# One more pair of column tiles split in each row block, with a shorter load ring and a longer ring of split parts

## The chip, the cores and the metric

The kernel runs on one core of one Trainium2 chip. The metric is the device time of one execution in microseconds (us). TensorE (PE in the profile) does the matrix products, VectorE (DVE) and ScalarE (ACT) the elementwise work, GpSimd (POOL) a few small operations and some transfers, and SyncE (SP) issues most transfers (DMA).

## The reference, cut to what matters

A graph layer is followed by a routed feed-forward layer, all in float32, over N = 4096 rows of width 128:

```
x_t     = logmap0(h)                 # h: a matrix-vector step of the layernormed x, 4096 x 128
support = adj @ x_t                  # adj: 4096 x 4096
x       = x + relu and maps of support, row by row (norms, tanh, ...)
x       = x + FFN(layernorm(x))      # 64 groups of 64 rows, each with one of 16 experts
```

The product `adj @ x_t` is the part that the change touches. It reads 64 MB of `adj`.

## The kernel before, in words

**Blocks, tiles and halves.** The 4096 rows of `support` are worked off in 8 row blocks of 512 (`BLOCKS`). For one block, PE sums 32 products into one PSUM bank: tile t multiplies 128 columns of `adj` (128 x 512, moving) by the 128 x 128 tile t of x_t. Four tiles are a chunk `c` (0 to 7), two tiles are a *half* (`SUBS = 2` halves in a chunk); a half of `adj` is 128 x 1024 float32, 512 KB, and one transfer.

**Two ways to multiply.** A *native* tile is one float32 matmul (lines 1259 and 1268), which shows as two records. A *split* tile is three matmuls in the format fp32r (lines 1280 to 1282): ACT copies a half to `adj_hi`, rounded to fp32r (`split_hi`, line 569), DVE subtracts to get the rest, `adj_lo` (`split_lo`, line 993), and PE adds up hi x hi, lo x hi and hi x lo. `xt_hi` and `xt_lo` are the same for x_t and are made once, in block 0. Block 0 is native throughout. In blocks 1 to 7 chunks 0 to 6 (14 halves, 28 tiles) are split, and chunk 7 (4 tiles) is native.

**Rings.** SP loads halves into `raw`, a ring of `RING` = 7 units; a unit comes free when DVE has made the lo part (`lo_made`, lines 391 to 396), in block 0 when PE has used it. The native chunk has its own buffer `last` (1 MB). The hi and lo parts lie in a ring of `PART` = 4 halves: ACT waits before it writes half h until PE has used half h - 4 (`half_used`, line 568).

**Order beside the split.** Each engine runs its program in order, and the work on the rows of earlier blocks is put behind fixed chunks. In block b:

- ACT, after the halves of chunk 1: `support(b-1)` copies the finished bank (waits for `native_used`); after chunk 2: `squares(b-1)` (waits for PE's transposes), after chunk 3: `relu_squares`, after chunk 4: two copies of block b-2, after chunk 6: a tanh.
- DVE, after chunk 2: `normalise(b-2)`, after 4: the norms' floor (`post` step 0), after 5: the gains (`post` step 1, lines 1038 to 1044), after 6: `post` steps 2 and 3 (residual sum, statistics, variance; lines 695, 1051 to 1064; here called the *row stage*).
- PE, after chunk 0: `rows_of_block` (four transposes, line 1229), after chunk 2 eight transposes (lines 1237, 1244).
- POOL takes the power -0.5 of the norms (line 465) and of the variance (line 471).

DVE's loop, and the two calls that matter here:

```
for c in range(CHUNKS):
    if c < SPLIT:
        split_lo(b, par, c)
...
    if c == DVE_X2_AT:            # 6
        post(b - 1, 1 - par, 2)
        post(b - 1, 1 - par, 3)
```

After block 7 comes a tail: the last rows are finished, `h0` is made from 36 matmuls (line 1311), and 40 slots of expert layers run (lines 1343 to 1363).

Of the kernel before, what the change touches and what calls it, by code (L numbers as in the profile page):

```python
# [29 lines left out]
P = 128  # L30
# [8 lines left out]
CHUNKS = KT // CK  # L39
CW = CK * ROWS  # L40
SUBS = 2
PART = 4
SW = CW // SUBS
SK = CK // SUBS
SPLIT = CHUNKS - 1
HALVES = SPLIT * SUBS
RING = HALVES // 2

LAYERS, EXPERTS = 2, 16
E1 = EXPERTS + 1  # L50
# [43 lines left out]
def build(nc, x, x_t, adj_t, w, bias, route, wi_t, bi, wr_t, ws_t, wo_t, bo, x2t_dram, out_t):  # L94
    with ExitStack() as ctx:
# [9 lines left out]


        xm = sb("xm", [P, KT, D])
        raw = sb("raw", [P, RING * SW + CW])


        weff = sb("weff", [P, LAYERS * KH, E1, HB])
# [3 lines left out]
        wo_sb = sb("wo_sb", [P, KH, D])  # L115
        bo_col = sb("bo_col", [P, 1])
        b_col = sb("b_col", [P, 1])
        b_bc = sb("b_bc", [P, D])
        ident = sb("ident", [P, P])
        ones = sb("ones", [P, P])  # L120
        work = sb("work", [P, 2, 512])
        sq = sb("sq", [P, 2, 512])
        rl = sb("rl", [P, 512])
        xr = sb("xr", [P, 2, TILES, D])
# [45 lines left out]
        with ExitStack() as split:  # L170
            def sb_split(name, shape):
                return split.enter_context(nc.sbuf_tensor(name, shape, F32R))

            adj_lo = sb_split("adj_lo", [P, PART, SW])
            adj_hi = sb_split("adj_hi", [P, PART, SW])
            xt_hi = sb_split("xt_hi", [P, SPLIT * CK, D])
            xt_lo = sb_split("xt_lo", [P, SPLIT * CK, D])
        x2t = sb("x2t", [P, N])
        f_w = [sb(f"f_w{n}", [P, LAYERS * KH * HB]) for n in range(4)]
        f_h0 = [sb(f"f_h0_{n}", [P, HID]) for n in range(4)]  # L180

        xnt = xm[:, :, :].rearrange("p t d -> p (t d)")


        TRASH = GROUPS

        h0 = raw[:, 0:KH * N].rearrange("p (k n) -> p k n", k=KH)
        f_h1 = [work[:, 0, n * HID:(n + 1) * HID] for n in range(2)]
        f_h2 = [work[:, 1, n * HID:(n + 1) * HID] for n in range(2)]
        f_o = [rl[:, n * P:(n + 1) * P] for n in range(4)]  # L190
# [125 lines left out]
                skip_runtime_bounds_check_because=BOUNDED)[1]  # L316

        unit = [raw[:, r * SW:(r + 1) * SW] for r in range(RING)]
        last = raw[:, RING * SW:RING * SW + CW]

        def part_of(par, half):

            return ((1 - par) * (HALVES % PART) + half) % PART

        def unit_full(b, half):
            return (2 * b + half // RING + 1) * 16

        def h0_at(n):

# [18 lines left out]
        def _(sp):  # L348
# [27 lines left out]

            for r in range(RING):
                sp.dma_start(unit[r], adj_t[0, :, r * SW:(r + 1) * SW]).then_inc(unit_loaded[r], 16)
            sp.dma_start(last, adj_t[0, :, SPLIT * CW:]).then_inc(last_loaded, 16)

            def load_experts(lk):
                sp.dma_start(weff[:, lk, 0:EXPERTS, :], wr_t[:, lk, :, :]).then_inc(wr_loaded[lk], 16)
# [3 lines left out]
            def load_block(b, par):  # L386
                for h in range(HALVES):
                    if isinstance(b, int) and b == 0 and h < RING:
                        continue

                    if isinstance(b, int) and b * HALVES + h - RING < HALVES:
                        sp.wait_ge(first_used, b * HALVES + h - RING + 1)
                    else:
                        sp.wait_ge(lo_made, (b - 1) * HALVES + h - RING + 1)
                    sp.dma_start(unit[h % RING], adj_t[bass.ds(b, 1), :, h * SW:(h + 1) * SW].rearrange("a p n -> (a p) n")
                                 ).then_inc(unit_loaded[h % RING], 16)
                    if isinstance(b, int) and b == 0 and h == RING + 1:
                        load_experts(1)
                if not (isinstance(b, int) and b == 0):
                    sp.wait_ge(native_used, b)  # L400
                    sp.dma_start(last, adj_t[bass.ds(b, 1), :, SPLIT * CW:].rearrange("a p n -> (a p) n")
                                 ).then_inc(last_loaded, 16)
            blocks(sp, load_block)
            load_experts(2)
# [99 lines left out]
        def _(act):  # L504
# [58 lines left out]
                    nc.scalar.activation(xm[:, t, :], xm[:, t, :], ACT.Copy, scale=row[20][:, t:t + 1]).then_inc(mx_scaled, 1)  # L563

            def split_hi(b, par, c):
                for h in range(c * SUBS, (c + 1) * SUBS):
                    act.wait_ge(unit_loaded[h % RING], unit_full(b, h))
                    wait(act, half_used, (b - 1) * HALVES + h - PART + 1)
                    nc.scalar.activation(adj_hi[:, part_of(par, h), :], unit[h % RING], ACT.Copy).then_inc(hi_made, 1)  # L569

            def hi_quad(g):
                act.wait_ge(xt_sum, 4 * g + 4)
                nc.scalar.activation(xt_hi[:, 4 * g:4 * g + 4, :], xm[:, 4 * g:4 * g + 4, :], ACT.Copy).then_inc(xt_hi_made, 1)

            def support(b, par):
                act.wait_ge(native_used, b + 1)
# [32 lines left out]
            def block_step(b, par):  # L609
                if isinstance(b, int) and b == 0:  # L610
                    act.wait_ge(gains_ready[0], 1)
                    scale_quad(0)
                    scale_quad(1)
                    factor_tanh(1)
                    scale_quad(2)
                    mx_copy(6)
                    scale_quad(3)
                    mx_copy(7)
                    logs(1, 3)
                    for g in range(3):  # L620
                        hi_quad(g)
                    act.wait_ge(gains_ready[1], 1)
                    scale_quad(4)
                    hi_quad(3)
                    for g in range(4, SPLIT):
                        scale_quad(g + 1)
                        hi_quad(g)
                    return
                for c in range(CHUNKS):
                    if c < SPLIT:  # L630
                        split_hi(b, par, c)
                    if c == ACT_SUPPORT_AT:
                        support(b - 1, 1 - par)
                    if c == ACT_SQUARES_AT:
                        squares(b - 1, 1 - par)
                    if c == ACT_RELU_SQUARES_AT:
                        relu_squares(b - 1)
                    if c == ACT_FINAL_AT and not (isinstance(b, int) and b < 2):
# [51 lines left out]
        def _(dve):  # L690
# [296 lines left out]
                ins.then_inc(meta_ready, 1)  # L987

            def split_lo(b, par, c):
                for h in range(c * SUBS, (c + 1) * SUBS):  # L990
                    at = part_of(par, h)
                    dve.wait_ge(hi_made, (b - 1) * HALVES + h + 1)
                    V.tensor_tensor(adj_lo[:, at, :], unit[h % RING], adj_hi[:, at, :].bitcast(F32),  # L993
                                    ALU.subtract).then_inc(lo_made, 1)

            def rest_of_second_half(first):
# [12 lines left out]
                        next(beside[0], None)  # L1009

            def lo_quad(g):
                quad = slice(4 * g, 4 * g + 4)
                dve.wait_ge(xt_hi_made, g + 1)
                V.tensor_tensor(xt_lo[:, quad, :], xm[:, quad, :], xt_hi[:, quad, :].bitcast(F32),
                                ALU.subtract).then_inc(xt_ready, 1)
# [58 lines left out]
            def block_step(b, par):  # L1074
                if isinstance(b, int) and b == 0:

                    beside[0] = rest_of_second_half(beside[0])
                    for g in range(4):
                        sum_quad(g)
                    for _ in beside[0]:  # L1080
                        pass
                    beside[0] = tables()
                    sum_quad(4)
                    for g in range(SPLIT):
                        if g + 5 < QUADS:
                            sum_quad(g + 5)
                        lo_quad(g)
                        next(beside[0], None)
                    for _ in beside[0]:
                        pass  # L1090
                    dve.wait_ge(meta_ready, 1)

                    dve.wait_ge(xt_sum, KT)
                    return
                for c in range(CHUNKS):
                    if c < SPLIT:
                        split_lo(b, par, c)
                    if c == DVE_NORMALISE_AT and not (isinstance(b, int) and b < 2):
                        normalise(b - 2, par)
                    if c == DVE_MAX_AT:  # L1100
# [86 lines left out]
        def _(pe):  # L1187
# [59 lines left out]
            def block_step(b, par):  # L1247
                first = isinstance(b, int) and b == 0
                wait(pe, support_copied, b - 1)
                for c in range(CHUNKS):  # L1250
                    for k in range(CK):
                        t = c * CK + k
                        half, k_in = c * SUBS + k // SK, k % SK
                        if c == SPLIT:
                            if k == 0:
                                pe.wait_ge(last_loaded, b * 16 + 16)
                            if first:
                                pe.wait_ge(xt_sum, t + 1)
                            mm = T.matmul(bank[par][:, :], xm[:, t, :], last[:, k * ROWS:(k + 1) * ROWS],  # L1259
                                          start=False, stop=(t == KT - 1))  # L1260
                            if k == CK - 1:
                                mm.then_inc(native_used, 1)
                            continue
                        if first:
                            if k_in == 0:
                                pe.wait_ge(unit_loaded[half % RING], unit_full(0, half))
                            pe.wait_ge(xt_sum, t + 1)
                            mm = T.matmul(bank[par][:, :], xm[:, t, :], unit[half % RING][:, k_in * ROWS:(k_in + 1) * ROWS],  # L1268
                                          start=(t == 0), stop=False)
# [159 lines left out]
```

## Time and profile before

| what | value |
|---|---|
| three runs | 353.85, 354.69, 354.83 us, median 354.69 |
| profiled execution: its time, its span | 353.42 us, 351.8 us |
| mean granted TensorE clock | 0.976 of full speed |
| busy: PE, DVE, ACT, POOL | 322.6, 269.9, 233.7, 88.6 us |
| transfers | 88.77 MB, 252 GB/s over the span |

The span goes from the first to the last instruction; what lies around it in the profiled execution is 353.42 - 351.8 = 1.6 us. Line numbers are those of the kernel before. A PE record of a 512-column matmul lasts longer than the distance to the next one, as matmuls overlap; the distance from start to start is what one costs.

### The profile page before, as it was taken

The numbers are of one execution on the slowest core, as the hardware profiler recorded it, in microseconds if no ns is written. First come the engines' busy times: TensorE is split into PE (matmuls) and PEld (weight loads), VectorE is DVE, ScalarE is ACT, GpSimd is POOL, SyncE is SP. The second block draws the span as 40 slices with busy tenths as digits, with TensorE's granted clock in tenths as the row PEclk, the third lists the DMA queues.
The fourth block names the chain that finished last, engine by engine and source line by source line (L and its number), as shares of the span: only waits on it lengthen the run. The fifth ranks groups of instructions, "written<-read, shape, count | busy, mean of one in ns | idle before, by whom it ended". The sixth has DMA issues, their size and how long they took to land.

```text
span 351.8 us, 6949 instructions
## 1 busy us (share of the span) xinstructions
PE 322.6 (92%) x1737; PEld 256.3 (73%) x1737; DVE 269.9 (77%) x764; ACT 233.7 (66%) x569; POOL 88.6 (25%) x130
## 2 busy tenths in 40 slices
PE   1854969999999999999999999999879999999995
PEld 1753424587687786886877868864479999999995
DVE  3896798579989889898899898867267677777771
ACT  1695784397795895967949968717456666666663
POOL 2100000002722031032120320312164455555520
PEclk9976899999999999999999999999899999999999
DMA  6899798999999999999999999993001111111111
GB/s 202 320 381 419 272 395 284 299 347 364 358 331 379 407 326 409 371 370 406 322 338 413 398 402 375 355 421 126 0 6 33 30 27 29 30 30 30 30 32 30
DMA packets 33124, 88.77 MB, mean 252 GB/s; under 512 B 14544, under 2 KB 15056, under 8 KB 31440
## 3 DMA queue, kind: packets, MB, share of 16 engines
q1 hardware_dynamic: 31984, 84.87, 65.5%
q0 software_dynamic: 1120, 3.67, 3.0%
q8 instruction: 8, 0.13, 0.2%
q14 instruction: 12, 0.10, 0.1%
HBM read 84.33 MB, written 4.19 MB: 252 GB/s over the span
## 4 chain that ended last, share of the span: by engine, by line
PE 76%; DVE 9%; ACT 7%; issue 3%; POOL 2%; DMA 2%; POOLq 0%; SPq 0%; DVEq 0%; ACTq 0%
PE banks L1280 11%; PE banks L1282 11%; PE banks L1281 11%; PE banks L1343 10%; PE banks L1351 10%; PE banks L1259 8%; PE banks L1363 5%; PE banks L1268 3%; PE banks L1311 2%; DMA xt_in<-x_t 2%; ACT sq L516 1%; DVE xm L695 1%; DVE sc L695 1%; POOL ga L465 1%; ACT xm L563 1%
## 5 line engine op out<-in xcount | busy, mean ns | idle before, releaser
L993 DVE TENSOR_TENSOR adj_lo<-raw,adj_hi 128x1024 fp32r<-128x1024 f32 x98 | 116.5, 1227 | 19.8 <-ACT adj_hi L569 17.1
L569 ACT ACTIVATE adj_hi<-raw 128x1024 fp32r<-128x1024 f32 x98 | 102.5, 1065 | 36.5 <-DMA raw<-adj_t 20.9
L1280 PE MATMUL banks<-adj_hi,xt_hi 128*128 128x512 f32 x196 | 80.5, 411 | 0.4 <-DVE adj_lo L993 0.4
L675 ACT ACTIVATE work<-banks,f_w 128x128 f32<-128x128 f32 x160 | 54.5, 366 | 36.4 <-PE banks L1351 29.8
L1282 PE MATMUL banks<-adj_hi,xt_lo 128*128 128x512 f32 x196 | 76.5, 390 | 0.0
L1281 PE MATMUL banks<-adj_lo,xt_hi 128*128 128x512 f32 x196 | 76.3, 389 | 0.0
L1116 DVE TENSOR_TENSOR f_w<-weff,ws 128x1028 f32<-128x1028 f32 x40 | 49.2, 1233 | 22.9 <-ACT work L675 21.6
L497 POOL COPY f_h<-raw 128x128 f32 x80 | 44.2, 582 | 46.7 <-PE banks L1343 37.2
L1343 PE MATMUL banks<-f_h,f_w 128*128 128x128 f32 x320 | 42.4, 276 | 1.8 <-issue 1.4
L1280 PEld LDWEIGHTS banks<-adj_hi,xt_hi 128*128 128x128 f32 x196 | 36.8, 188 | 9.4 <-issue 1.9
L1281 PEld LDWEIGHTS banks<-adj_lo,xt_hi 128*128 128x128 f32 x196 | 36.9, 188 | 8.8 <-issue 1.7
L1282 PEld LDWEIGHTS banks<-adj_hi,xt_lo 128*128 128x128 f32 x196 | 36.8, 188 | 7.9
L1351 PE MATMUL banks<-work,f_w 128*128 128x128 f32 x320 | 42.4, 275 | 0.0
L1343 PEld LDWEIGHTS banks<-f_h,f_w 128*128 128x128 f32 x320 | 38.9, 192 | 2.3 <-issue 1.7
L1351 PEld LDWEIGHTS banks<-work,f_w 128*128 128x128 f32 x320 | 38.9, 192 | 0.2 <-ACT work L675 0.2
L465 POOL TENSOR_TENSOR ga<-ga,f_expo 128x8 f32<-128x8 f32 x8 | 14.2, 1773 | 69.2 <-DVE ga L1034 69.2
L1268 PE MATMUL banks<-raw,xm 128*128 128x512 f32 x56 | 26.5, 631 | 3.4 <-DVE xm L695 3.4
L1259 PE MATMUL banks<-raw,xm 128*128 128x512 f32 x64 | 28.8, 592 | 0.0
L471 POOL TENSOR_TENSOR rstd_b<-var_b,f_expo 128x4 f32<-128x4 f32 x8 | 13.1, 1632 | 53.3 <-DVE var_b L1064 53.3
L1363 PE MATMUL banks<-work,wo_sb 128*128 128x128 f32 x160 | 24.5, 276 | 0.5 <-ACT work L675 0.5
L1176 DVE SCALAR_TENSOR_TENSOR rl<-banks,bo_col,x2t 128x64 f32<-128x64 f32 x80 | 18.8, 277 | 6.2 <-PE banks L1363 6.2
L1268 PEld LDWEIGHTS banks<-raw,xm 128*128 128x128 f32 x56 | 10.9, 200 | 16.9 <-issue 15.0
(205 smaller groups left out, 355.2 us busy)
## 6 DMA issues: line engine op xcount, KB each, us to landing
raw<-adj_t SPq DMA_DIRECT2D x112, 512.0 KB, 7.2
weff<-wr_t SPq DMA_DIRECT2D x4, 2056.0 KB, 15.8
raw<-adj_t SPq DMA_DIRECT2D x8, 1024.0 KB, 8.2
out_t<-rl SPq DMA_DIRECT2D x80, 32.0 KB, 1.5
xm<-x SPq DMA_DIRECT2D x4, 512.0 KB, 6.6
xt_in<-x_t SPq DMA_DIRECT2D x4, 512.0 KB, 8.3
xr<-x POOLq DMA_DIRECT2D x8, 256.0 KB, 8.2
x2t_dram<-x2t_out POOLq DMA_DIRECT2D x6, 256.0 KB, 7.1
```

Source lines behind the costliest of these rows:

```text
L497: nc.gpsimd.tensor_copy(f_h0[q][:, :].rearrange("p (k g n) -> p k g n", k=KH, g=2)[:, :, g, :], h0[:, :, bass.ds(src[g], GR)]).then_inc(ga ...
L569: nc.scalar.activation(adj_hi[:, part_of(par, h), :], unit[h % RING], ACT.Copy).then_inc(hi_made, 1)
L675: nc.scalar.activation(dst[:, k * P:(k + 1) * P], bank[first + k][:, 0:P], ACT.Relu, bias=weights[:, at:at + 1]).then_inc(made, 1)
L993: V.tensor_tensor(adj_lo[:, at, :], unit[h % RING], adj_hi[:, at, :].bitcast(F32), ALU.subtract).then_inc(lo_made, 1)
L1116: V.tensor_tensor(f_w[q][:, :].rearrange("p (k n) -> p k n", n=HB), weff[:, :, bass.ds(e, 1), :].rearrange("p k a n -> p k (a n)"), ws[:, ...
L1259: mm = T.matmul(bank[par][:, :], xm[:, t, :], last[:, k * ROWS:(k + 1) * ROWS], start=False, stop=(t == KT - 1))
L1268: mm = T.matmul(bank[par][:, :], xm[:, t, :], unit[half % RING][:, k_in * ROWS:(k_in + 1) * ROWS], start=(t == 0), stop=False)
L1280: T.matmul(bank[par][:, :], xt_hi[:, t, :], hi, start=(t == 0), stop=False)
L1281: T.matmul(bank[par][:, :], xt_hi[:, t, :], lo, start=False, stop=False)
L1282: mm = T.matmul(bank[par][:, :], xt_lo[:, t, :], hi, start=False, stop=False)
L1343: mm = T.matmul(bank[L0_BANK + m][:, 0:P], weights(w, 0, k, m), h[:, k * P:(k + 1) * P], start=(k == 0), stop=(k == KH - 1))
L1351: mm = T.matmul(bank[L1_BANK + m][:, 0:P], weights(w, 1, k, m), h[:, k * P:(k + 1) * P], start=(k == 0), stop=(k == KH - 1))
```

## The change

In blocks 1 to 7, 15 halves (30 tiles) are split, and only the last two tiles are native. `raw` is a ring of six units that runs on over two blocks (30 halves are five rounds), `last` is one half (512 KB), and the parts ring has five places. `xt_hi` and `xt_lo` get 30 tiles. To make room, `ones` and the bias row `b_bc` lie in the second row of `work`, which is first written in block 2, and `h0`, which used to lie over `raw`, is a tensor of its own over the space of the split parts. Nothing is moved in the order of the work on the rows: half 14 is now chunk 7's only half on ACT and DVE, behind what stands after chunk 6.

```
-PART = 4
+PART = 5
-SPLIT = CHUNKS - 1
-HALVES = SPLIT * SUBS
-RING = HALVES // 2
+HALVES = CHUNKS * SUBS - 1
+SPLIT_TILES = HALVES * SK
+SPLIT_QUADS = (SPLIT_TILES + 3) // 4
+RING = 6
-        raw = sb("raw", [P, RING * SW + CW])
+        raw = sb("raw", [P, RING * SW + SW])
-        b_bc = sb("b_bc", [P, D])
-        ones = sb("ones", [P, P])
+        ones, b_bc = work[:, 1, 0:P], work[:, 1, P:P + D]
-            xt_hi = sb_split("xt_hi", [P, SPLIT * CK, D])
-            xt_lo = sb_split("xt_lo", [P, SPLIT * CK, D])
+            xt_hi = sb_split("xt_hi", [P, SPLIT_TILES, D])
+            xt_lo = sb_split("xt_lo", [P, SPLIT_TILES, D])
+        h0 = sb("h0", [P, KH, N])
-        h0 = raw[:, 0:KH * N].rearrange("p (k n) -> p k n", k=KH)
+        def halves_of(c):
+            return [h for h in range(c * SUBS, (c + 1) * SUBS) if h < HALVES]
-        def unit_full(b, half):
-            return (2 * b + half // RING + 1) * 16
+        def quad_of(g):
+            return slice(4 * g, min(4 * g + 4, SPLIT_TILES))
+        def unit_of(par, half):
+            return (par * HALVES + half) % RING
+        def unit_full(b, par, half):
+            return HALVES * 16 // RING * (b - par) + ((par * HALVES + half) // RING + 1) * 16
...
             def split_hi(b, par, c):
-                for h in range(c * SUBS, (c + 1) * SUBS):
-                    act.wait_ge(unit_loaded[h % RING], unit_full(b, h))
+                for h in halves_of(c):
+                    act.wait_ge(unit_loaded[unit_of(par, h)], unit_full(b, par, h))
...
                 for c in range(CHUNKS):
-                    if c < SPLIT:
-                        split_hi(b, par, c)
+                    split_hi(b, par, c)
...
             def split_lo(b, par, c):
-                for h in range(c * SUBS, (c + 1) * SUBS):
+                for h in halves_of(c):
...
                 for c in range(CHUNKS):
-                    if c < SPLIT:
-                        split_lo(b, par, c)
+                    split_lo(b, par, c)
...
-                        if c == SPLIT:
-                            if k == 0:
+                        if half == HALVES:
+                            if k_in == 0:
                                 pe.wait_ge(last_loaded, b * 16 + 16)
```

## Rows read from the trace of the kernel before

**Rows 1.** Windows by stage, one row block: busy us (and count) of each engine, clock, DMA

```profile
115.61:139.49 23.88, 23.88 (x106) 18.50 (x105) 20.72 (x41) 18.67 (x36) 4.06 (x4) 1.00 1.00 378
```

**Rows 2.** Chain of waits in order of time: start, us, what

```profile
112.18 3.43 PE banks L1259 x8
...
136.06 3.43 PE banks L1259 x8
```

**Rows 3.** Timeline of PE, block 3: start, us, line, what

```profile
118.21 0.60 PE L1229 MATMUL banks<-ident,work 128*128 128x128 f32 x4
...
134.54 0.39 PE L1280 MATMUL banks<-adj_hi,xt_hi 128*128 128x512 f32 x1
135.22 0.39 PE L1280 MATMUL banks<-adj_hi,xt_hi 128*128 128x512 f32 x1
135.90 3.60 PE L1259 MATMUL banks<-raw,xm 128*128 128x512 f32 x8
```

**Rows 4.** Timeline of DVE, block 3; in brackets idle time before, and its releaser

```profile
122.02 2.36 DVE L993 TENSOR_TENSOR adj_lo<-raw,adj_hi 128x1024 fp32r<-128x1024 f32 x2 [0.21 <-ACT adj_hi L569]
125.07 2.36 DVE L993 TENSOR_TENSOR adj_lo<-raw,adj_hi 128x1024 fp32r<-128x1024 f32 x2 [0.69 <-ACT adj_hi L569]
...
127.94 2.38 DVE L993 TENSOR_TENSOR adj_lo<-raw,adj_hi 128x1024 fp32r<-128x1024 f32 x2 [0.42 <-ACT adj_hi L569]
...
131.53 2.36 DVE L993 TENSOR_TENSOR adj_lo<-raw,adj_hi 128x1024 fp32r<-128x1024 f32 x2
133.80 0.15 DVE L695 SCALAR_TENSOR_TENSOR ga<-ga 128x4 f32<-128x4 f32 x1
...
136.47 0.17 DVE L1064 TENSOR_SCALAR var_b<-mv_b 128x4 f32<-128x4 f32 x1
137.05 1.22 DVE L993 TENSOR_TENSOR adj_lo<-raw,adj_hi 128x1024 fp32r<-128x1024 f32 x1 [0.41 <-issue]
```

**Rows 5.** Timeline of ACT, block 3

```profile
116.10 0.58 ACT L577 ACTIVATE work<-banks 128x512 f32<-128x512 f32 x1
117.10 1.06 ACT L569 ACTIVATE adj_hi<-raw 128x1024 fp32r<-128x1024 f32 x1 [0.42 <-PE banks L1282]
118.47 1.06 ACT L569 ACTIVATE adj_hi<-raw 128x1024 fp32r<-128x1024 f32 x1 [0.30 <-PE banks L1282]
119.43 0.26 ACT L584 ACTIVATE sq<-banks 128x128 f32<-128x128 f32 x1
...
126.83 2.23 ACT L569 ACTIVATE adj_hi<-raw 128x1024 fp32r<-128x1024 f32 x2
```

**Rows 6.** Timeline of DVE and POOL where block 2 passes into block 3

```profile
112.59 0.17 DVE L1064 TENSOR_SCALAR var_b<-mv_b 128x4 f32<-128x4 f32 x1
...
112.70 2.36 DVE L993 TENSOR_TENSOR adj_lo<-raw,adj_hi 128x1024 fp32r<-128x1024 f32 x2
112.86 1.97 POOL L471 TENSOR_TENSOR rstd_b<-var_b,f_expo 128x4 f32<-128x4 f32 x1 [6.91 <-DVE var_b L1064]
```

**Rows 7.** Chain of waits in block 1

```profile
83.93 1.24 DVE adj_lo L993
85.16 0.14 issue
85.30 0.47 PE banks L1280
```

**Rows 8.** Timeline of PE and DVE at the end of block 1

```profile
88.14 3.60 PE L1259 MATMUL banks<-raw,xm 128*128 128x512 f32 x8
...
89.00 1.23 DVE L993 TENSOR_TENSOR adj_lo<-raw,adj_hi 128x1024 fp32r<-128x1024 f32 x1
```

**Rows 9.** DMA issues by tile: count, KB each, median us from issue to landing

```profile
raw<-adj_t SPq DMA_DIRECT2D x112, 512.0 KB, 7.2
```

**Rows 10.** Timeline of SP's queue and ACT in block 0

```profile
55.50 4.41 SPq L395 DMA_DIRECT2D raw<-adj_t  x3
57.33 1.06 ACT L569 ACTIVATE adj_hi<-raw 128x1024 fp32r<-128x1024 f32 x1 [3.08 <-DMA raw<-adj_t]
59.54 1.06 ACT L569 ACTIVATE adj_hi<-raw 128x1024 fp32r<-128x1024 f32 x1 [1.15 <-DMA raw<-adj_t]
```

**Rows 11.** Timeline of POOL where block 3 passes into block 4

```profile
136.73 1.03 POOL L471 TENSOR_TENSOR rstd_b<-var_b,f_expo 128x4 f32<-128x4 f32 x1 [6.89 <-DVE var_b L1064]
```

**Rows 12.** Windows by stage in block 0, columns as in rows 1

```profile
36.00:38.00 2.00, 2.00 (x3) 0.68 (x3) 0.64 (x5) 1.99 (x5) 0.00 (x0) 0.50 0.62 263
50.00:52.00 2.00, 0.00 (x0) 0.00 (x0) 2.00 (x10) 2.00 (x8) 0.00 (x0) 1.00 1.02 420
```

More of the change, by code:

```diff
@@ L318, in build @@
         unit = [raw[:, r * SW:(r + 1) * SW] for r in range(RING)]
-        last = raw[:, RING * SW:RING * SW + CW]
+        last = raw[:, RING * SW:RING * SW + SW]
+        def halves_of(c):
+            return [h for h in range(c * SUBS, (c + 1) * SUBS) if h < HALVES]
         def part_of(par, half):
             return ((1 - par) * (HALVES % PART) + half) % PART
-        def unit_full(b, half):
-            return (2 * b + half // RING + 1) * 16
+        def quad_of(g):
[4 more added lines that the diff above has]
+            return HALVES * 16 // RING * (b - par) + ((par * HALVES + half) // RING + 1) * 16
         def h0_at(n):
@@ L378, in _ @@
                 sp.dma_start(unit[r], adj_t[0, :, r * SW:(r + 1) * SW]).then_inc(unit_loaded[r], 16)
-            sp.dma_start(last, adj_t[0, :, SPLIT * CW:]).then_inc(last_loaded, 16)
+            sp.dma_start(last, adj_t[0, :, HALVES * SW:]).then_inc(last_loaded, 16)
             def load_experts(lk):
@@ L394, in load_block @@
                         sp.wait_ge(lo_made, (b - 1) * HALVES + h - RING + 1)
-                    sp.dma_start(unit[h % RING], adj_t[bass.ds(b, 1), :, h * SW:(h + 1) * SW].rearrange("a p n -> (a p) n")
-                                 ).then_inc(unit_loaded[h % RING], 16)
+                    sp.dma_start(unit[unit_of(par, h)], adj_t[bass.ds(b, 1), :, h * SW:(h + 1) * SW].rearrange("a p n -> (a p) n")
+                                 ).then_inc(unit_loaded[unit_of(par, h)], 16)
                     if isinstance(b, int) and b == 0 and h == RING + 1:
@@ L400, in load_block @@
                     sp.wait_ge(native_used, b)
-                    sp.dma_start(last, adj_t[bass.ds(b, 1), :, SPLIT * CW:].rearrange("a p n -> (a p) n")
+                    sp.dma_start(last, adj_t[bass.ds(b, 1), :, HALVES * SW:].rearrange("a p n -> (a p) n")
                                  ).then_inc(last_loaded, 16)
@@ L565, in split_hi @@
             def split_hi(b, par, c):
-                for h in range(c * SUBS, (c + 1) * SUBS):
-                    act.wait_ge(unit_loaded[h % RING], unit_full(b, h))
+                for h in halves_of(c):
+                    act.wait_ge(unit_loaded[unit_of(par, h)], unit_full(b, par, h))
                     wait(act, half_used, (b - 1) * HALVES + h - PART + 1)
-                    nc.scalar.activation(adj_hi[:, part_of(par, h), :], unit[h % RING], ACT.Copy).then_inc(hi_made, 1)
+                    nc.scalar.activation(adj_hi[:, part_of(par, h), :], unit[unit_of(par, h)], ACT.Copy).then_inc(hi_made, 1)
             def hi_quad(g):
-                act.wait_ge(xt_sum, 4 * g + 4)
-                nc.scalar.activation(xt_hi[:, 4 * g:4 * g + 4, :], xm[:, 4 * g:4 * g + 4, :], ACT.Copy).then_inc(xt_hi_made, 1)
+                act.wait_ge(xt_sum, quad_of(g).stop)
+                nc.scalar.activation(xt_hi[:, quad_of(g), :], xm[:, quad_of(g), :], ACT.Copy).then_inc(xt_hi_made, 1)
             def support(b, par):
@@ L624, in block_step @@
                     hi_quad(3)
-                    for g in range(4, SPLIT):
-                        scale_quad(g + 1)
+                    for g in range(4, SPLIT_QUADS):
+                        if g + 1 < QUADS:
+                            scale_quad(g + 1)
                         hi_quad(g)
@@ L989, in split_lo @@
             def split_lo(b, par, c):
-                for h in range(c * SUBS, (c + 1) * SUBS):
+                for h in halves_of(c):
                     at = part_of(par, h)
                     dve.wait_ge(hi_made, (b - 1) * HALVES + h + 1)
-                    V.tensor_tensor(adj_lo[:, at, :], unit[h % RING], adj_hi[:, at, :].bitcast(F32),
+                    V.tensor_tensor(adj_lo[:, at, :], unit[unit_of(par, h)], adj_hi[:, at, :].bitcast(F32),
                                     ALU.subtract).then_inc(lo_made, 1)
@@ L1011, in lo_quad @@
             def lo_quad(g):
-                quad = slice(4 * g, 4 * g + 4)
+                quad = quad_of(g)
                 dve.wait_ge(xt_hi_made, g + 1)
@@ L1083, in block_step @@
                     sum_quad(4)
-                    for g in range(SPLIT):
+                    for g in range(SPLIT_QUADS):
                         if g + 5 < QUADS:
@@ L1258, in block_step @@
                                 pe.wait_ge(xt_sum, t + 1)
-                            mm = T.matmul(bank[par][:, :], xm[:, t, :], last[:, k * ROWS:(k + 1) * ROWS],
+                            mm = T.matmul(bank[par][:, :], xm[:, t, :], last[:, k_in * ROWS:(k_in + 1) * ROWS],
                                           start=False, stop=(t == KT - 1))
@@ L1265, in block_step @@
                             if k_in == 0:
-                                pe.wait_ge(unit_loaded[half % RING], unit_full(0, half))
+                                pe.wait_ge(unit_loaded[half % RING], unit_full(0, 0, half))
                             pe.wait_ge(xt_sum, t + 1)
```

## The prediction, made before the changed kernel ran

> **What bounds the kernel now.** I read the row blocks first, as windows by stage. In a block PE is busy for all of its 23.88 us, DVE for 20.72 and ACT for 18.67 [rows 1]. The chain of waits says the same: from one native chunk to the next it runs through PE alone, 23.88 us apart [rows 2]. So in blocks 2 to 7 PE sets the pace and everything else has slack. The question is how much slack, and where. For that I put the timelines of PE, DVE and ACT of one block side by side: block 3, from 115.61 to 139.49.
>
> DVE's lead over PE is not the same along a block. At its last pair of halves it is done at 131.53 + 2.36 = 133.89 [rows 4], and PE starts half 13 at 134.54 [rows 3]: 0.65 us of lead. Then DVE goes into the row stage, until 136.47 + 0.17 = 136.64, and makes no lo part in that time [rows 4]. PE lives through it on the native chunk, which needs nothing from DVE and takes 3.43 us [rows 2]. That is the place to look at, since the change shortens this chunk and puts a half that needs DVE ahead of it.
>
> **What the change saves on PE.** A native tile costs 3.43 / 4 = 0.858 us [rows 2]; a split tile is the distance between two starts of line 1280, 135.22 - 134.54 = 0.68 [rows 3]. Two tiles a block: 2 x (0.858 - 0.68) = 0.36 us. Seven blocks: 2.5 us.
>
> **What it adds to ACT and DVE.** One copy of 1.06 us [rows 5] and one subtract of 1.22 us [rows 4] a block. As a sum this fits: 20.72 + 1.22 = 21.9 of 23.5 us on DVE. But the subtract of half 14 stands behind the row stage in DVE's order, and PE wants that half where the native chunk starts today, at 135.90 [rows 3]. DVE can start it when the row stage is over: 0.06 us before the end of the variance, as at the passage from block 2 to 3 (112.70 against 112.76) [rows 6]. (The 0.41 us of idle ahead of the subtract in rows 4 lies at the turn of DVE's loop; after the change that turn comes behind half 14.) So 136.58 + 1.22 = 137.80. PE starts 0.14 us after a subtract that it waited for [rows 7]: 137.94, which is 2.04 us late.
>
> Behind that wait on PE stand the two native tiles, and behind these the copy of the bank on ACT (`support`), the next halves' order on ACT, and the next block's transposes. So the whole block slips, not one engine.
>
> **What the fifth part gives back.** ACT waits for PE to free a part before halves 4 and 5 (0.42 and 0.30 us) [rows 5]. With five parts it does not. Half 4 can then follow `support` directly. That copy cannot start before the bank is done, 115.61, so half 4 runs from about 116.2, half 5 from about 117.2 to 118.25. Next in ACT's order are the squares, which need PE's transposes, over at 118.21 + 0.60 = 118.81 [rows 3]. They start today at 119.43 [rows 5], after the change at 118.85: 0.58 us earlier. From there to half 10 (126.83) the timeline of ACT shows no idle time, and DVE waits for ACT ahead of halves 8 and 10 (0.69 and 0.42 us) [rows 4]; so the 0.58 us reaches half 10 whole, and from 127.94 DVE has work without a wait. The bounds are 0 and 1.36 us, the time PE needs for a half, which is the most that one more part can be worth; I take 0.58, since the transposes stand in the trace.
>
> Late by 2.04 - 0.58 = 1.46, less 0.36 saved: +1.10 us a block, six blocks (2 to 7): +6.6.
>
> **Block 1.** DVE's first subtract behind its row stage ends at 89.00 + 1.23 = 90.23 and PE starts the native chunk at 88.14 [rows 8]. With the same 0.58 and 0.14: 90.23 - 0.58 + 0.14 = 89.79, 1.65 later than today; less 0.36: +1.3 us.
>
> **What I cost at nothing.** In block 0 the shorter ring fetches half h when PE has used half h - 6; five native halves of 2 x 0.858 = 1.72 us lie between, 8.6 us, and a load takes 4.0 (a lone one, issued at 55.50 and copied at 59.54) [rows 10] to 7.2 us (the median) [rows 9]. The two more tiles of `xt_hi` and `xt_lo` fall into ACT's wait for data (3.08 us) [rows 10]. `ones` and `b_bc` are read in block 0 alone, and `work`'s second row is written in block 2. `h0` is written after the last split product. If this cover were gone, what a load or a copy came late would be lost once, in block 0, and not in every block. Past block 0 the unit for half 5 of the next block comes free only with half 14; that is priced as a rival.
>
> **The sum.** 353.42 + 6.6 + 1.3 = 361.3 us for an execution like the profiled one. The median of the runs shown is 1.27 us above it, which would give 362.6. I say 362.0. With the bounds of the fifth part: at 0 us, 6 x 1.68 + 1.86 = +11.9, 365.3 to 366.6; at 1.36 us, 6 x 0.32 + 0.50 = +2.4, 355.8 to 357.1.
>
> **A rule against the change.** POOL's power of the variance starts right behind the row stage, just where half 14's subtract now stands. In the trace the two overlap both ways: the subtract first, and POOL takes 1.97 us [rows 6]; POOL first, and it takes 1.03 us while the subtract beside it still takes 1.22 [rows 4, 11]. The Trainium skill, "SBUF — State Buffer", section "Who interferes with whom", says that a DVE instruction with two SBUF inputs contends with a GpSimd instruction that reads SBUF, and that whoever issues first keeps the shared ports for its whole instruction while the other fully blocks. By that rule POOL's slow case is explained, and a subtract behind POOL's start would be 1.03 us later still; by the rows it is not held up. The sum goes by the rows.
>
> **Rivals.**
>
> - *Half 14 is hidden, faster.* DVE waits for ACT three times ahead of halves 6, 8 and 10 (0.21, 0.69, 0.42) [rows 4]. If the fifth part let ACT run ahead so far that these waits went too, DVE could gain its whole 1.36 and more. It decides at a gain of 2.04 us at half 13: then PE never waits and the time is 354.0 - 2.5, about 351.5. Against it: ACT has no idle time between the squares and half 10, and its start is tied to PE's transposes. Chance 0.08.
> - *Even, 354.7.* The gain is near 1.68 us, and saving and wait cancel. Chance 0.04.
> - *Loads come late.* Half 14's subtract would end at 137.22, and only then is half 5 of the next block fetched. The next block would begin near 140.4, and ACT must start half 5 by about 142.5, so that the squares are not later than the transposes: 5.3 us for the load. The median load takes 7.2 us, a lone one 4.0 [rows 9, 10]; the queue holds few loads at that moment, as none was issued during the row stage. At 7.2 it costs 1.7 to 1.9 us more in six blocks: about 372. Chance 0.06.
> - *The subtract is blocked by POOL.* 1.03 us [rows 11] more in seven blocks: 369. This is what the rule of the page named above would make of it if POOL came first. Chance 0.03.
> - *PE's clock falls in its new waits.* From 36 to 38 us the granted clock was 0.50, 1.2 of 2.4 GHz [rows 12]. If each of the seven waits brought a stretch like these 2 us, it would cost 1 us each, 7 in all: 369. Against it: PE was idle from 50 to 52 with the clock at 1.00 [rows 12]. Chance 0.03.
>
> **How the numbers follow.** The forecast (PE waits for half 14 in every block) has 0.76. A measurement of this kernel can tell about 0.3%, 1.1 us, from no change. Faster has the first rival, 0.08; the same, the second, 0.04; slower, the forecast and the last three, 0.88. The range takes the forecast's bounds and the even case, 354.5 to 367, about 0.8; what is left out is the fast rival and the three slow ones.
>
> **What would show it.** Right: in each of blocks 1 to 7 one idle time of PE of 1.2 to 1.7 us, ended by line 993, ahead of half 14; blocks about 25.0 us apart; DVE's row stage straight before that subtract; no wait of ACT for PE at halves 4 and 5, and its squares starting with the end of the transposes; a native stretch of 1.72 us. Wrong: no such idle time (the lead grew by over 2 us), waits of ACT for DMA ahead of halves 4 to 6, a POOL power that starts before the subtract and holds it up, or a granted clock of 0.50 inside the blocks.

## The result, and the profile after

| | before | after |
|---|---|---|
| median of four runs each, in one job (us) | 354.27 (353.50 to 354.83) | 363.15 (360.96 to 363.56) |
| profiled execution: time, span (us) | 353.42, 351.8 | 362.75, 361.3 |
| mean granted TensorE clock | 0.976 | 0.976 |

After to before is 1.024, 95% interval [1.0191, 1.0288]: slower by 2.4%. The forecast was 362.0 us. (Of all runs in this document one, of 365.06 us with half loads, fell into a slow state and is left out of its median.)

**Row blocks first.** Windows of the changed kernel, one row block from bank end to bank end (columns as in [rows 1]):

```profile
120.55:145.58 25.03, 23.83 (x108) 18.81 (x107) 22.07 (x42) 18.82 (x36) 4.99 (x4) 1.00 0.98 355
```

A block lasts 25.03 us instead of 23.88, and PE, which was busy for all of it, now has 1.2 us idle. The timeline of PE in the same stretch says where:

```profile
117.61 0.50 PE L1292 MATMUL banks<-adj_hi,xt_hi 128*128 128x512 f32 x1 [1.21 <-DVE adj_lo L1006]
119.10 1.88 PE L1271 MATMUL banks<-raw,xm 128*128 128x512 f32 x4
...
123.56 0.60 PE L1241 MATMUL banks<-ident,work 128*128 128x128 f32 x4
...
139.90 0.39 PE L1292 MATMUL banks<-adj_hi,xt_hi 128*128 128x512 f32 x1
...
141.03 0.39 PE L1294 MATMUL banks<-adj_hi,xt_lo 128*128 128x512 f32 x1
142.62 0.50 PE L1292 MATMUL banks<-adj_hi,xt_hi 128*128 128x512 f32 x1 [1.20 <-DVE adj_lo L1006]
144.11 1.88 PE L1271 MATMUL banks<-raw,xm 128*128 128x512 f32 x4
```

One wait a block, at half 14, ahead of the two native tiles, ended by DVE's subtract (line 1006, which is 993 of before). It stands at 117.61 and 142.62, and so on to 242.75: six waits of 1.20 or 1.21 us in blocks 2 to 7. What a wait costs is a little more than what is shown as idle, because the modelled end of a matmul lies behind the next start: from 141.03 to 142.62 are 1.59 us, where 0.23 is usual, so 1.36 us are lost. Half 14's own six matmuls then take 1.49 us (142.62 to 144.11), where a half usually takes 1.36. Together that is 1.5 us a block, and by as much 25.03 lies above the 23.52 that PE's saving alone would give (23.88 - 0.36). Half 13 starts at 139.90.

The timeline of DVE shows what PE waits for:

```profile
132.73 2.36 DVE L1006 TENSOR_TENSOR adj_lo<-raw,adj_hi 128x1024 fp32r<-128x1024 f32 x2 [0.43 <-ACT adj_hi L582]
...
136.29 2.36 DVE L1006 TENSOR_TENSOR adj_lo<-raw,adj_hi 128x1024 fp32r<-128x1024 f32 x2
138.57 0.15 DVE L708 SCALAR_TENSOR_TENSOR ga<-ga 128x4 f32<-128x4 f32 x1
...
141.24 0.17 DVE L1077 TENSOR_SCALAR var_b<-mv_b 128x4 f32<-128x4 f32 x1
141.34 4.63 DVE L1006 TENSOR_TENSOR adj_lo<-raw,adj_hi 128x1024 fp32r<-128x1024 f32 x4
```

Halves 12 and 13 end at 136.29 + 2.36 = 138.65, 1.25 us ahead of PE. Then comes the row stage, from 138.57 to 141.41, with no idle time shown, and straight behind it half 14, the first of the four subtracts in the last row, which ends at 142.57. In ACT's timeline the two signs of the fifth part are to be seen, and a third thing:

```profile
121.02 0.60 ACT L590 ACTIVATE work<-banks 128x512 f32<-128x512 f32 x1 [0.48 <-PE banks L1271]
121.51 2.01 ACT L582 ACTIVATE adj_hi<-raw 128x1024 fp32r<-128x1024 f32 x2
124.20 0.28 ACT L597 ACTIVATE sq<-banks 128x128 f32<-128x128 f32 x1 [0.68 <-PE banks L1241]
...
136.07 1.06 ACT L582 ACTIVATE adj_hi<-raw 128x1024 fp32r<-128x1024 f32 x1
140.25 1.06 ACT L582 ACTIVATE adj_hi<-raw 128x1024 fp32r<-128x1024 f32 x1 [3.11 <-DMA raw<-adj_t]
```

Halves 4 and 5 (121.51) wait for no part any more, and the squares start with the end of PE's transposes (123.56 + 0.60 = 124.16). The third thing is the copy at 140.25: half 0 of the next block waits 3.11 us for its load. From these the chain of waits makes a false trail:

```profile
132.78 7.36 DMA raw<-adj_t
...
140.25 1.07 ACT adj_hi L582
141.34 1.24 DVE adj_lo L1006
142.57 0.04 issue
142.62 0.50 PE banks L1292
```

It reads as if a transfer of 7.36 us had released PE. But the copy at 140.25 is that of half 0, and the subtract at 141.34 is that of half 14, whose copy was done at 136.07 + 1.06 = 137.13. The copy of half 0 only happens to end, at 141.31, where the subtract starts. DVE's timeline has no idle time there, so it was its own order that held half 14. Whether loads matter all the same is what the experiments have to say; over the whole run the page has ACT's waits for DMA at 35.5 us, against 20.9 before:

```profile
L582 ACT ACTIVATE adj_hi<-raw 128x1024 fp32r<-128x1024 f32 x105 | 108.0, 1068 | 36.2 <-DMA raw<-adj_t 35.5
L1292 PE MATMUL banks<-adj_hi,xt_hi 128*128 128x512 f32 x210 | 87.2, 415 | 9.9 <-DVE adj_lo L1006 9.8
```

The second row holds most of the price: PE's waits for a lo part ahead of a split tile, 9.8 us in all (0.4 before). It is the row to compare kernels by.

**Block 1.** The timelines of ACT and PE at its beginning and end:

```profile
60.95 1.06 ACT L582 ACTIVATE adj_hi<-raw 128x1024 fp32r<-128x1024 f32 x1 [5.48 <-DMA raw<-adj_t]
...
71.68 1.06 ACT L582 ACTIVATE adj_hi<-raw 128x1024 fp32r<-128x1024 f32 x1 [1.44 <-DMA raw<-adj_t]
72.64 0.26 ACT L597 ACTIVATE sq<-banks 128x128 f32<-128x128 f32 x1
```

```profile
90.93 0.47 PE L1292 MATMUL banks<-adj_hi,xt_hi 128*128 128x512 f32 x1 [1.95 <-DVE adj_lo L1006]
...
92.38 3.57 PE L1271 MATMUL banks<-raw,xm 128*128 128x512 f32 x4
```

Half 0 is copied at 60.95, before at 57.33 [rows 10]. Half 5 is copied at 71.68, after a wait for its load, and the squares follow at 72.64, 1.5 us behind the end of PE's transposes (70.56 + 0.60 = 71.16). The chain of waits goes through that load:

```profile
66.26 5.39 DMA raw<-adj_t
```

Half 14 starts at 90.93, and the four native records behind it take 3.57 us where 1.88 is the rule. Windows show why, and that the same thing was elsewhere before (PEclk is the third column from the right):

```profile
92.00:94.00 2.00, 2.00 (x5) 0.94 (x4) 2.00 (x2) 0.62 (x1) 2.00 (x3) 0.60 0.83 252
94.00:96.00 2.00, 2.00 (x4) 0.90 (x3) 2.00 (x2) 0.01 (x1) 2.00 (x2) 0.55 1.02 383
...
250.00:252.00 2.00, 2.00 (x6) 0.86 (x5) 1.76 (x7) 0.66 (x2) 1.16 (x1) 1.00 0.65 277
```

The kernel before, behind the blocks:

```profile
250.00:252.00 2.00, 2.00 (x4) 0.96 (x3) 0.00 (x0) 0.73 (x2) 0.00 (x0) 0.50 0.00 0
252.00:254.00 2.00, 2.00 (x4) 0.77 (x4) 0.00 (x0) 1.08 (x2) 0.00 (x0) 0.68 0.00 0
```

After, the granted clock falls to 1.2 of 2.4 GHz for a stretch in block 1 and stays at 1.00 behind the blocks; before it was the other way round. Either costs about 1.7 us: 3.57 - 1.88 here, and behind the blocks the second 16 matmuls of `h0` took 7.02 us before and take 5.33 after. So the two cancel in the total of these two executions, which is luck.

### The profile page after: what moved, and what is told of

Its sections match the earlier page's. It is cut to its first block, busy times and chain, and to the rows that moved or that the text cites. A ratio compares the mean times of both kernels' runs of the same rounds, so it can differ in the third digit from the quotient of the medians.

```text
span 361.3 us, 7041 instructions
## 1 busy us (share of the span) xinstructions
PE 322.7 (89%) x1751; PEld 258.1 (71%) x1751; DVE 277.6 (77%) x772; ACT 240.0 (66%) x577; POOL 90.8 (25%) x130
## 4 chain that ended last, share of the span: by engine, by line
PE 50%; DVE 18%; ACT 12%; issue 10%; DMA 5%; POOL 2%; SPq 1%; POOLq 0%; DVEq 0%; ACTq 0%
PE banks L1355 10%; PE banks L1363 10%; DVE adj_lo L1006 6%; PE banks L1375 5%; PE banks L1292 5%; PE banks L1294 4%; PE banks L1293 4%; PE banks L1271 4%; DMA raw<-adj_t 4%; ACT adj_hi L582 3%; PE banks L1280 3%; DMA xt_in<-x_t 2%; PE banks L1323 1%; DVE st_b L1068 1%; ACT sq L529 1%
## 5 line engine op out<-in xcount | busy, mean ns | idle before, releaser
L1006 DVE TENSOR_TENSOR adj_lo<-raw,adj_hi 128x1024 fp32r<-128x1024 f32 x105 | 124.2, 1228 | 22.9 <-ACT adj_hi L582 22.1
L582 ACT ACTIVATE adj_hi<-raw 128x1024 fp32r<-128x1024 f32 x105 | 108.0, 1068 | 36.2 <-DMA raw<-adj_t 35.5
L1292 PE MATMUL banks<-adj_hi,xt_hi 128*128 128x512 f32 x210 | 87.2, 415 | 9.9 <-DVE adj_lo L1006 9.8
L1294 PE MATMUL banks<-adj_hi,xt_lo 128*128 128x512 f32 x210 | 82.0, 391 | 0.0
L1293 PE MATMUL banks<-adj_lo,xt_hi 128*128 128x512 f32 x210 | 81.9, 390 | 0.0
L1292 PEld LDWEIGHTS banks<-adj_hi,xt_hi 128*128 128x128 f32 x210 | 39.6, 189 | 23.1 <-DVE adj_lo L1006 9.8
L510 POOL COPY f_h<-h 128x128 f32 x80 | 43.9, 577 | 45.4 <-PE banks L1355 37.6
L1293 PEld LDWEIGHTS banks<-adj_lo,xt_hi 128*128 128x128 f32 x210 | 39.5, 188 | 9.3 <-issue 1.9
L1294 PEld LDWEIGHTS banks<-adj_hi,xt_lo 128*128 128x128 f32 x210 | 39.4, 188 | 8.5
L1280 PE MATMUL banks<-raw,xm 128*128 128x512 f32 x60 | 28.2, 628 | 3.4 <-DVE xm L708 3.4
L475 POOL DMA_DIRECT2D xr<-x x7 | 5.5, 791 | 80.5 <-PE banks L1256 72.9
L1188 DVE SCALAR_TENSOR_TENSOR rl<-banks,bo_col,x2t 128x64 f32<-128x64 f32 x80 | 18.9, 277 | 5.9 <-PE banks L1375 5.9
```

The source lines that it names most:

```text
L510: nc.gpsimd.tensor_copy(f_h0[q][:, :].rearrange("p (k g n) -> p k g n", k=KH, g=2)[:, :, g, :], h0[:, :, bass.ds(src[g], GR)]).then_inc(ga ...
L582: nc.scalar.activation(adj_hi[:, part_of(par, h), :], unit[unit_of(par, h)], ACT.Copy).then_inc(hi_made, 1)
L1006: V.tensor_tensor(adj_lo[:, at, :], unit[unit_of(par, h)], adj_hi[:, at, :].bitcast(F32), ALU.subtract).then_inc(lo_made, 1)
L1292: T.matmul(bank[par][:, :], xt_hi[:, t, :], hi, start=(t == 0), stop=False)
L1293: T.matmul(bank[par][:, :], xt_hi[:, t, :], lo, start=False, stop=False)
L1294: mm = T.matmul(bank[par][:, :], xt_lo[:, t, :], hi, start=False, stop=False)
```

## The experiments

**Order theory:** half 14's subtract stands behind the row stage in DVE's order, and PE waits for it. **Load theory:** the ring of six brings `adj` too late, ACT's copies are late, and with them DVE. Each kernel is the changed one with one edit. The ratios are to the kernel before, on the same chip. They come from the runs themselves and are not quotients of the medians. The third column is the sum of PE's waits for a lo part, the fourth that of ACT's waits for a load, both from the profile of one execution.

| kernel | median us (runs) | PE for lo parts | ACT for loads | to before [95%] |
|---|---|---|---|---|
| before, in the first and second job | 353.27 (22), 353.00 (24) | 0.4 | 20.9 | |
| changed kernel | 363.15 (4) | 9.8 | 35.5 | 1.024 [1.0191, 1.0288] |
| row stage behind half 14 | 356.38 (12) | 3.6 | 39.4 | 1.0073 [1.0041, 1.0106] |
| native tiles ahead of half 14 | 356.06 (11) | 2.2 | 37.9 | 1.0091 [1.0056, 1.0127] |
| variance alone behind half 14 | 361.68 (4) | 8.5 | 35.6 | 1.0226 [1.0168, 1.0283] |
| half loads | 359.67 (3) | 9.2 | 11.3 | 1.0228 [1.0147, 1.0310] |
| native ahead, half loads | 351.76 (10) | 0.2 | 10.8 | 0.9973 [0.9947, 0.9999] |
| row stage behind, half loads | 351.70 (10) | 0.8 | 11.5 | 0.9982 [0.9953, 1.0011] |
| both orders | 355.19 (7) | 2.0 | 38.1 | 1.0084 [1.0053, 1.0115] |
| parts ring of three | 383.96 (2) | 18.9 | 16.5 | 1.0893 [1.0851, 1.0935] |

**1. Row stage behind half 14.** DVE makes half 14 first, then steps 2 and 3 of `post`.

```diff
-DVE_NORMALISE_AT, DVE_MAX_AT, DVE_GAINS_AT, DVE_X2_AT = 2, 4, 5, 6
+DVE_NORMALISE_AT, DVE_MAX_AT, DVE_GAINS_AT, DVE_X2_AT = 2, 4, 5, 7
```

> The row stage of DVE (post steps 2 and 3) goes behind half 14 instead of in front of it; nothing else differs from the changed kernel. Order theory (half 14's lo part is late because it stands behind the row stage): that part follows half 13 by 1.14 us, PE wants it 1.36 us after half 13 and has 1.24 us of lead there, so the wait of 1.36 us goes in blocks 2 to 7; the row stage is then covered by half 14 and the two native tiles (3.08 us) with some 0.6 us to spare. Blocks of 23.5 us, span 349.5 to 350.5, about 1% under the kernel before the change even in the worst case 0.3%. Load theory (the ring of six brings the data late and that sets the block): the loads are the same, blocks stay at 24.5 to 25 us and the span at 358 to 361.

The wait ahead of half 14 is gone in blocks 2 to 5 and 7, and the median is 6.8 us below that of the changed kernel. So the order theory holds for the main term. But the profiled span, 355.4 us, is 5 us above its number. PE waits in the timeline at another place now, half 0, and ACT shows why there is too little lead:

```profile
116.68 0.47 PE L1292 MATMUL banks<-adj_hi,xt_hi 128*128 128x512 f32 x1 [0.40 <-DVE adj_lo L1006]
141.57 0.50 PE L1292 MATMUL banks<-adj_hi,xt_hi 128*128 128x512 f32 x1 [0.53 <-DVE adj_lo L1006]
```

```profile
134.48 1.06 ACT L582 ACTIVATE adj_hi<-raw 128x1024 fp32r<-128x1024 f32 x1 [1.14 <-DMA raw<-adj_t]
137.55 1.06 ACT L582 ACTIVATE adj_hi<-raw 128x1024 fp32r<-128x1024 f32 x1 [2.01 <-DMA raw<-adj_t]
```

Half 14 (134.48) and half 0 (137.55) are copied late because their loads are late.

**2. Native tiles ahead of half 14.** DVE's order stays; PE does tiles 30 and 31 first, so the row stage is hidden behind them as before.

```diff
-                    for k in range(CK):
+                    for k in ((2, 3, 0, 1) if c == CHUNKS - 1 and not first else range(CK)):
```

(`support` then waits for half 14 instead of the native tiles, and the last matmul of the bank is that of tile 29.)

> PE multiplies the two native tiles ahead of half 14 instead of behind it (blocks 1 to 7); ACT's copy of the bank waits for half 14 instead of the native tiles. DVE's order is that of the changed kernel. Order theory: half 14 is wanted 1.72 us later and was 1.36 us late, so the wait goes with 0.3 us to spare; blocks of 23.5 to 23.6 us, span 349.5 to 350.8. Load theory: the loads are the same, blocks stay at 24.5 to 25 us and the span at 358 to 361.

The wait at half 14 shrank to 0.3 us or less. From block 4's native stretch to block 5's (163.23 to 186.76) the distance was 23.53 us: the order theory's number. But the mean distance from block 2's stretch to block 7's was 24.02, and the profiled span, 353.5 us, is 2.7 us above the theory's range. In some blocks a load was late in earnest, as in ACT's timeline where block 2 passes into block 3; the last row is half 0, for which PE then waited 0.33 us:

```profile
109.33 1.06 ACT L582 ACTIVATE adj_hi<-raw 128x1024 fp32r<-128x1024 f32 x1 [1.36 <-DMA raw<-adj_t]
...
111.69 1.06 ACT L582 ACTIVATE adj_hi<-raw 128x1024 fp32r<-128x1024 f32 x1 [1.20 <-DMA raw<-adj_t]
115.61 1.06 ACT L582 ACTIVATE adj_hi<-raw 128x1024 fp32r<-128x1024 f32 x1 [2.87 <-DMA raw<-adj_t]
```

**3. The variance alone behind half 14.** A small dose of the same: step 3 of `post` is moved, step 2 stays.

```diff
                     if c == DVE_X2_AT:
                         post(b - 1, 1 - par, 2)
+                    if c == DVE_X2_AT + 1:
                         post(b - 1, 1 - par, 3)
```

> Only the last part of the row stage (post step 3, four aggregates and the variance, 0.57 us) goes behind half 14. Order theory: the wait of PE shrinks by 0.5 to 0.6 us in each of seven blocks, blocks of 24.45 us, span 357.0 to 358.0 (with a clock stretch in block 1 as in the changed kernel). Load theory: no change from the changed kernel, 360.5 to 361.5.

PE's wait in the timeline of block 2:

```profile
115.91 0.50 PE L1293 MATMUL banks<-adj_hi,xt_hi 128*128 128x512 f32 x1 [0.81 <-DVE adj_lo L1006]
```

The wait ahead of half 14 fell from 1.21 to 0.81 us, and most blocks are 24.6 us apart instead of 25.03: the subtract starts 0.13 us behind the statistics instead of 0.55, some 0.4 us sooner, and PE's wait is 0.4 shorter. That answers to the dose as the order theory says, though the expectation had put the dose at 0.5 to 0.6 us and the blocks at 24.45. The span does not tell: at 360.4 us it is where the load theory put it, and two blocks were longer, 25.16 and 24.89 us with waits of 1.33 and 1.06. As a whole this run is inconclusive.

**4. Half loads.** From block 1 on each unit's load is 256 KB.

```diff
-                    sp.dma_start(unit[unit_of(par, h)], adj_t[bass.ds(b, 1), :, h * SW:(h + 1) * SW] ...
+                    part = SW if isinstance(b, int) and b == 0 else SW // 2
+                    sp.dma_start(unit[unit_of(par, h)][:, 0:part], adj_t[bass.ds(b, 1), :, h * SW:h * SW + part] ...
```

> From block 1 on each unit is filled by half only (512 of its 1024 columns, 256 KB); the rest of the unit is left as it was, so this kernel leaves out half of the reading of adj in blocks 1 to 7. All other work is the same. Order theory: blocks 2 to 7 stay at 25.0 us; only block 1, where ACT waited for loads, gains 1 to 1.5 us; span 359 to 360.5. Load theory: with half the bytes the loads are never late, blocks fall to 23.5 to 23.9 us, span 350 to 353.

```profile
89.50 0.47 PE L1293 MATMUL banks<-adj_hi,xt_hi 128*128 128x512 f32 x1 [1.93 <-DVE adj_lo L1007]
114.50 0.50 PE L1293 MATMUL banks<-adj_hi,xt_hi 128*128 128x512 f32 x1 [1.22 <-DVE adj_lo L1007]
139.51 0.50 PE L1293 MATMUL banks<-adj_hi,xt_hi 128*128 128x512 f32 x1 [1.21 <-DVE adj_lo L1007]
```

ACT's waits for loads fell to a third, and PE's wait at half 14 did not move: the same 1.21 us, blocks 25.03 apart. For blocks 2 to 7 the load theory falls, and the DMA piece in the chain above is shown to be a coincidence. Block 1 is another matter: half 14 starts at 89.50 instead of 90.93, so 1.4 us of block 1 were the loads'. The 1.4 us are there at the squares already, which wait for PE's transposes here and not for half 5:

```profile
71.21 0.28 ACT L598 ACTIVATE sq<-banks 128x128 f32<-128x128 f32 x1 [0.70 <-PE banks L1242]
```

The profiled span, 358.2 us, is 0.8 us under the order theory's range; its granted clock was 0.981, that of the changed kernel 0.976.

**5 and 6. Each order with half loads.** Experiments 1 and 2 left 3 to 5 us open. Either DVE, with 15 subtracts and the row stage, is full by then, or loads are the next limit.

> Native tiles ahead of half 14, and from block 1 on each unit's load is 256 KB instead of 512 KB (half the reading of adj is left out). With the native tiles ahead alone the blocks were 23.52 us apart where nothing disturbed them and 24.02 in the mean. If late loads are what lengthens the disturbed blocks, all blocks from 2 on are now 23.5 apart, 6 x 0.5 = 3 us less, and block 1 is about 1 us shorter: a span of 349.5 to 350.5 us, about 2 us under the kernel before. If DVE is what lengthens them (15 subtracts and the row stage fill its block), the mean stays at 24.0 and the span at 352.5 to 354.

> Row stage behind half 14, and from block 1 on each unit's load is 256 KB instead of 512 KB (half the reading of adj is left out). With the row stage moved alone PE waited 0.4 to 0.7 us at half 0 of four blocks, and the blocks were 24.25 apart in the mean. If DVE sets this (the row stage and half 0's subtract, 6.3 us, with only half 14 and the native tiles of PE, 3.1 us, and the lead beside them), the waits at half 0 stay in every block and the blocks are about 23.9 apart: a span of 352 to 354. If late loads set it, the waits go, the blocks are 23.55 apart and the span is 350 to 351.

(By PE's native stretches, from block 2's to block 7's, the mean with the row stage moved alone is 24.4, not 24.25.) The page of the first, native tiles ahead, and two of its native stretches on PE:

```profile
L583 ACT ACTIVATE adj_hi<-raw 128x1024 fp32r<-128x1024 f32 x105 | 107.0, 1067 | 15.7 <-DMA raw<-adj_t 10.8
L1296 PE MATMUL banks<-adj_hi,xt_hi 128*128 128x512 f32 x210 | 85.4, 407 | 0.2 <-DVE adj_lo L1010 0.2
```

```profile
160.42 1.88 PE L1275 MATMUL banks<-raw,xm 128*128 128x512 f32 x4
...
183.95 1.88 PE L1275 MATMUL banks<-raw,xm 128*128 128x512 f32 x4
```

PE waits 0.2 us in all, and the blocks are 183.95 - 160.42 = 23.53 us apart, in both kernels from block 3's native stretch on. The two distances before are longer, 23.96 and 23.82 us here, and why is open. So DVE is not too full; loads were the next limit. The saving that the prediction gave PE, 23.88 - 0.36 = 23.52, is there once nothing stands in its way. With the row stage behind, half 0's lead is down to 0.05 to 0.2 us: DVE is near its limit, but PE hardly waits for it (0.8 us in all). The profiled spans, 351.1 and 348.9 us, are 0.6 us above and 1.1 us under the ranges for late loads, at granted clocks of 0.971 and 0.980; the blocks decide here, not the spans.

**7. Both orders**, with whole loads.

> Native tiles ahead of half 14 and the row stage behind it. Order theory with DVE as the limit at half 0: half 14 has about 2 us of lead, but what moved is only the place of 1.72 us of native work within the same stretch, so half 0 waits as with the row stage moved alone: blocks 24.0 to 24.25 apart, a median of 355 to 356.5. If late loads of half 14 are what is left, these are hidden now by the lead, the blocks are 23.5 to 23.7 apart and the median is 352 to 353.5.

The median is the first theory's number: half 14 has about 2 us of lead, and PE waits at half 0 of several blocks as in experiment 1. But experiment 6 has shown that the reason given there, DVE as the limit, is wrong: with half loads the same order of DVE lets half 0 pass.

**8. Parts ring of three.**

```diff
-PART = 5
+PART = 3
```

> Parts ring of three in place of five, nothing else. If the parts ring sets the lead that DVE can have at half 13 (order theory), the lead falls from 1.24 us to 0.3 or less, the wait ahead of half 14 grows from 1.21 to over 2.1 us in every block, and ACT waits for PE ahead of most halves: blocks 26 apart or more, a span of 367 to 375. If the lead at half 13 is set elsewhere (the transposes alone, or loads), the wait stays near 1.2 and the span near 361.

```profile
171.74 0.50 PE L1292 MATMUL banks<-adj_hi,xt_hi 128*128 128x512 f32 x1 [0.56 <-DVE adj_lo L1006]
176.78 0.50 PE L1292 MATMUL banks<-adj_hi,xt_hi 128*128 128x512 f32 x1 [1.99 <-DVE adj_lo L1006]
```

```profile
L582 ACT ACTIVATE adj_hi<-raw 128x1024 fp32r<-128x1024 f32 x105 | 110.4, 1063 | 67.0 <-PE banks L1294 49.6
```

The wait ahead of half 14 grew to 1.99 us with a second one of 0.56 ahead of it, ACT waits 49.6 us for PE to free a part, and blocks are 28 us apart. So a ring of three sets the lead with which DVE goes into the row stage. That a ring of five does is not shown: there ACT waits at most 0.7 us for parts in all (36.2 - 35.5), and what its squares wait for is PE's transposes. The span, 382.5 us, is 7.5 us above the upper end of what was expected.

None of the versions that read all of `adj` beats the kernel before. Experiments 5 and 6, which leave out half of the reading, are only 0.3% and 0.2% under it, the second with 1 inside its interval; so a ring of more units could win little. There is no room for it beside five parts, and it was not tried.

## Why the prediction came out as it did, step by step

- **The wait at half 14: right.** The subtract behind the row stage was to come 2.04 us late, less what the fifth part gives back: 1.46. It cost 1.5 a block. Experiments 1 and 2 move either side of this wait, and it goes, with most of the time; experiment 4 leaves it alone.
- **The fifth part gives back 0.58: right in size and reason.** DVE's lead at half 13 went from 0.65 us [rows 3, 4] to 1.25, and the squares start with the end of the transposes. A ring of four in the changed kernel was not run; by these numbers its wait would be some 0.6 us longer, an estimate. With three, in experiment 8, it was 1.99.
- **Blocks 2 to 7: +1.10 each forecast, +1.15 measured** (25.03 against 23.88), 6.9 us in place of 6.6. That it is so close is in part luck: PE started 0.05 us behind the subtract (142.57 to 142.62) and not 0.14, and half 14's slower matmuls, which the sum did not have, took 0.13 more.
- **Block 1: +1.3 forecast, about +2.7 measured** (without the stretch at half clock). This is the step that failed, together with the part "What I cost at nothing". With half loads blocks 1 and 2 together are 2.44 us longer than before, from the first split tile of block 1 to that of block 3; less 1.15 for block 2 that leaves 1.3 for block 1, the forecast. The other 1.4 us are loads. The prediction looked at block 0's own halves, for which the cover of 8.6 us held. It missed the first halves of block 1: there are 15 halves ahead of them instead of 14 and six units instead of seven, so a unit comes free for them two native halves later, 2 x 1.72 = 3.4 us. Half 0 was copied 60.95 - 57.33 = 3.6 us later, but that alone is not what costs: with half loads it was still copied at 60.33. The load that costs is half 5's. Its unit comes free when PE has used half 14 of block 0, at 66.07; the load takes 5.39 us from 66.26, and the squares behind it are late by the 1.4 us that block 1 loses. That is the rival "Loads come late", which the prediction priced for blocks 2 to 7 and not for block 1; a wait of ACT for DMA ahead of half 5 was one of its signs of being wrong. That such a loss would come once and not in every block, the prediction did say. PE's idle time at half 14 of block 1, 1.95 us, is also above the 1.2 to 1.7 of its signs, and stays so with half loads (1.93).
- **The clock: a rival with 0.03, and it came in one wait of seven.** +1.7 us in block 1, -1.6 behind the blocks, where the kernel before had such a stretch: luck, as far as the total goes. The stretch at half clock in block 1 came behind a PE wait of 1.95 us; experiment 4 has the same wait (1.93) and no such stretch there, and the six waits of 1.2 us had none either. What brings it stays open.
- **The sum.** Forecast +7.9; loads of block 1 +1.4, blocks 2 to 7 +0.3, block 1's start 0.2 us earlier, the clock +1.7 - 1.6: 9.5. Measured: 361.3 - 351.8 = 9.5 of span, 362.75 - 353.42 = 9.33 of time.
- **Loads as a rival.** It did not decide in blocks 2 to 7, for the reason that experiment 4 shows: half 14 was late anyhow. But its mechanism is there, one layer down: take the order's wait away and late loads hold back some 0.5 us a block (24.02 against 23.53). So even without the wait the change did not win, in any of experiments 1, 2 and 7.
- **The subtract blocked by POOL: did not happen.** POOL's power started 0.16 or 0.17 us behind each of these subtracts, as in this row of its timeline, and the subtract took 1.23 us.

```profile
141.50 1.96 POOL L484 TENSOR_TENSOR rstd_b<-var_b,f_expo 128x4 f32<-128x4 f32 x1 [6.88 <-DVE var_b L1077]
```

## What to carry to other kernels

When work that needs a helper engine takes the place of work that didn't, look at what stands ahead of it in the helper's program order: the sum of the helper's busy time (here 22 of 23.5 us) says that it fits, and the place says that it is late. Price the start-up by itself: a shorter ring moves the first loads of the next stage by whole ring places, even where the steady state hides it. And when a wait is taken away, run the kernel with half of the next suspect, since a limit one layer down is invisible as long as the first one covers it.

## What the runs showed of the hardware that was not expected

The power on POOL and the subtract on DVE meet in a lopsided way. With the subtract 0.16 or 0.17 us ahead, the power took 1.96 us in blocks 2 to 7 of the changed kernel and 1.92 in block 1. With the power ahead, as where the row stage comes last before the loop's turn (row stage behind half 14: power at 139.98, subtract at 140.29), it took 1.03 us. That is also its time where DVE's next instruction starts only 1.07 us behind it (237.25, in block 7 of the same kernel). The first row has the power ahead, the second, one block later, has the subtract ahead:

```profile
139.98 1.03 POOL L484 TENSOR_TENSOR rstd_b<-var_b,f_expo 128x4 f32<-128x4 f32 x1 [8.02 <-DVE var_b L1077]
163.92 1.97 POOL L484 TENSOR_TENSOR rstd_b<-var_b,f_expo 128x4 f32<-128x4 f32 x1 [8.04 <-DVE var_b L1077]
```

The subtract took 1.22 or 1.23 us in both orders [rows 4, 11]. The Trainium skill, "SBUF — State Buffer", section "Who interferes with whom", lets whoever issues first keep the shared ports for its whole instruction. The first case agrees with that (POOL is held up by 0.93 us); the second does not, as DVE, issuing 0.31 us behind POOL's start, lost nothing, and here the measurement decides. How much of POOL's span goes to reading SBUF, the trace does not show.

The spread of the kernel before, 349.7 to 353.5 us of span in 46 runs, goes in part with the mean granted clock: 349.8 to 350.2 us at 0.979 or 0.980, 351.4 to 352.7 at 0.976, 351.4 to 353.5 at 0.970 or 0.971. At 0.974 it does not: there both 349.7 and 351.5 occur. With such a spread a difference of 1 us needs many runs.
